# Second attention: mask rows inside its block, first buffers cleared and loaded in the state-space tail

### What is the reference?

```python
x = x + norm(attention1(norm(x)))       # causal, 16 heads of 8
x = x + norm(experts(norm(x)))          # top-1 of 8
x = x + norm(state_space(norm(x)))      # scan over 16 states
# fourth layer, on xn = norm(x):
q, k, v = heads(xn @ W_qkv)
sim = (unit(q_gate) * unit(q[:, 5:])).sum(-1).mean(-1)
sim = (sim - sim.min()) / (sim.max() - sim.min())      # over all four batches
pos = sim > 0.9
x_pos = softmax(q k / sqrt(8), keys: the first 5 and pos) v
x_neg = softmax(q k / sqrt(8), keys: the first 5 and not pos) v
out = first 5 rows: (x_pos + x_neg) / 2; other rows: x_pos if pos else x_neg
x = x + norm(out @ W_proj + b_proj)
```

### Which lines change?

- run_attention computes the limits and the mask rows at the start of its own block, when it runs the second attention; the block between the phases and its barrier are gone. The mask rows lie in W1's memory instead of work.
- The sync engine copies the mask rows of the first three groups straight from SBUF into their key and query buffers (48 transfers of one row, 16 per group), as soon as batch 0's rows are there; the stores of all mask rows to DRAM follow behind these.
- GpSimd clears the three key and three value buffers in the tail of the state-space phase, after its part of step 5 of the last unit.
- The sync engine loads the keys and queries of group 0 (first_load, 14 transfers) in that tail, ahead of the last unit's stores. ScalarE's queue loads those of groups 1 and 2 in the attention's block, after its mask rows.
- The state-space phase ends without a wait for its last stores; the sync engine waits for them ahead of group 2's step.

The diff, cut to its core:

```diff
@@ pe_max
-                if i == 0:
-                    pe.wait_ge(loaded[p], k * LOAD)
+                if i == 0 and NX and gi < NB:
+                    pe.wait_ge(x_loaded[p], 16 * 14)
+                    pe.wait_ge(x_masked[p], 16 * 4 * GH)
+                elif i == 0:
+                    pe.wait_ge(loaded[p], (k - 1 if NX else k) * LOAD)
...
                 if pr == "x":
-                    pe.wait_ge(s_xrows[p], 16 * GH)
@@ build
+        def limits(dve, d, lim_run):
...
@@ run_attention, sync
-                    for g in range(NB):
-                        sp.wait_ge(s_init[g], 1)
-                        t["sp_load"](sp, g, g)
-                        if NX:
-                            for j in range(GH):
-                                r = RT * (j % 2) + R_MASK
-                                sp.dma_start(x_cols(g, j)[r:r + 2, :], a["x_rows"]).then_inc(s_xrows[g], 16)
+                    if NX:
+                        sp.wait_ge(d["regs"], 1)
+                        for g in range(NB):
+                            for r in (0, RT):
+                                for k in range(2):
+                                    row = slice(r + R_MASK + k, r + R_MASK + k + 1)
+                                    src = mask_rows[RT + 32 * k:RT + 32 * k + 1, 0:S]
+                                    for i in range(2):
+                                        sp.dma_start(KP[g][row, i, :], src).then_inc(x_masked[g], 16)
+                                    src = mask_rows[32 * k:32 * k + 1, 0:S].rearrange("p (h n) -> p h n", h=2)
+                                    for j in (r // RT, r // RT + 2):
+                                        sp.dma_start(t["q_halves"](g, j)[row, :, :], src).then_inc(x_masked[g], 16)
+                        for b in range(0, B, 2):
+                            sp.wait_ge(d["regs"], b + 2)
...
+                        sp.wait_ge(d["stored"], 16 * 4 * (B // 2))
+                    else:
...
                     for g in range(GROUPS):
+                        if NX and g == 2:
+                            sp.wait_ge(c_stored, 16 * 2 * NS * 2 * B)
@@ run_attention, scalar
+                    if NX:
+                        for b in range(B):
...
+                        for g in range(1, NB):
+                            first_load(act, g)
@@ run_attention, vector
-                    nc.vector.memset(KP[0], 1.0).then_inc(s_init[0], 1)
+                    if NX:
+                        limits(dve, d, lim_run)
+                    else:
+                        nc.vector.memset(KP[0], 1.0).then_inc(s_init[0], 1)
@@ run_attention, gpsimd: the clears of KP, VP and ZEROS only if not NX
@@ state-space phase
+        def first_load(eng, g):
+            if g == 0:
+                eng.wait_ge(c_stored, 16 * 2 * NS * 2)
+            for r in (0, RT):
+                heads = scratch_k[g * GH + r // RT:(g + 1) * GH:2, 0:R_MASK, :].rearrange("i r n -> r i n")
+                eng.dma_start(KP[g][r:r + R_MASK, :, :], heads).then_inc(x_loaded[g], 16)
+                for j in (r // RT, r // RT + 2):
+                    src = scratch_q[g * GH + j, 0:R_MASK, :].rearrange("r (h n) -> r h n", h=2)
+                    dst = QF[g].rearrange("p (h n) -> p h n", h=2)[:, :, j * CH:(j + 1) * CH]
+                    eng.dma_start(dst[r:r + R_MASK, :, :], src).then_inc(x_loaded[g], 16)
+                    at = GH * CH + j * XQ
+                    eng.dma_start(QF[g][r:r + R_MASK, at:at + XQ], scratch_q[g * GH + j, 0:R_MASK, 0:XQ]).then_inc(x_loaded[g], 16)
+                    eng.dma_start(QF[g][r + R_MASK:r + HR, at:at + XQ], a["x_rows"]).then_inc(x_loaded[g], 16)
@@ state-space phase, sync
                 for t in (1, 2):
                     store(UN - 2, t)
+                sp.wait_ge(x_cleared, 3 * NB)
+                first_load(sp, 0)
                 for t in range(3):
                     store(UN - 1, t)
-                sp.wait_ge(c_stored, 16 * 2 * NS * UN)
@@ state-space phase, gpsimd
                 for k in range(DS):
                     post(UN - 1, k)
+                    if k == 5:
+                        pool.wait_ge(cs["y_sum"], CI * DS * UN)
+                        for p in range(NB):
+                            pool.memset(KP[p], 1.0).then_inc(x_cleared, 1)
+                        for p in range(NB):
+                            pool.memset(VP[p], 0.0).then_inc(x_cleared, 1)
+                            pool.wait_ge(x_cleared, NB + 2 * p + 1)
+                            pool.memset(VP[p][:, :, :, HD:2 * HD], 1.0).then_inc(x_cleared, 1)
                 late(UN - 1, 0)
@@ the block between the phases
-        mask_rows = work[:, 0:2, :].rearrange("p a n -> p (a n)").bitcast(BF16)
-        with nc.Block() as block:
-            @block.vector
-            def _(dve):
...
-                link(nc.vector.tensor_tensor(lim[:, 0:1], lim_run[0][:, 0:1], lim_run[1][:, 0:1], ALU.min))
...
-                for b in range(B):
-                    sims = h0[:, b * S:(b + 1) * S]
-                    link(nc.vector.tensor_scalar(sims, sims, lim[:, 0:1], lim[:, 3:4], ALU.subtract, ALU.mult))
-                    nc.vector.tensor_scalar(sims, sims, 0.9, None, ALU.is_gt).then_inc(d_sign, 1)
-            @block.scalar
-            def _(act):
-                for b in range(B):
-                    act.wait_ge(d_sign, b + 1)
-                    nc.scalar.activation(mask_rows[:, b * S:(b + 1) * S], h0[:, b * S:(b + 1) * S], ACT.Identity,
-                                         scale=col("mask_mul"), bias=col("mask_add")).then_inc(d_rows, 1)
-                    act.wait_ge(d_rows, b + 1)
-                    nc.scalar.activation(mask_rows[:, b * S:b * S + REG], h0[:, b * S:b * S + REG], ACT.Identity,
-                                         scale=0.0, bias=col("mask_reg")).then_inc(d_regs, 1)
-            @block.sync
-            def _(sp):
-                for b in range(0, B, 2):
-                    sp.wait_ge(d_regs, b + 2)
-                    for k, (dram, row) in enumerate(((scratch_q, R_MASK), (scratch_q, R_MASK + 1), (scratch_k, R_MASK),
-                                                     (scratch_k, R_MASK + 1))):
...
-                        sp.dma_start(dst, src).then_inc(d_stored, 16)
-                sp.wait_ge(d_stored, 16 * 4 * (B // 2))
-        end_phase()
         run_attention("e", False)
```

More of the change, by code:

```diff
@@ L396, in attention @@
             loaded = [sem(f"{tag}_loaded{p}") for p in range(NB)]
-            s_xrows = [sem(f"{tag}_xrows{p}") for p in range(NB)]
+            x_masked = [sem(f"{tag}_masked{p}") for p in range(NB)]
             m_rows = [[sem(f"{tag}_m_rows{unit}{p}") for p in range(NB)] for unit in range(UNITS)]
@@ L644, in attention, with link @@
             return dict(locals())
+        def limits(dve, d, lim_run):
+            lim = small[:, 0, 0:4]
+            count = [0]
+            def link(ins):
+                count[0] += 1
+                ins.then_inc(d["chain"], 1)
+                dve.wait_ge(d["chain"], count[0])
+            link(nc.vector.tensor_tensor(lim[:, 0:1], lim_run[0][:, 0:1], lim_run[1][:, 0:1], ALU.min))
+            link(nc.vector.tensor_tensor(lim[:, 1:2], lim_run[0][:, 1:2], lim_run[1][:, 1:2], ALU.max))
+            link(nc.vector.tensor_tensor(lim[:, 2:3], lim[:, 1:2], lim[:, 0:1], ALU.subtract))
+            link(nc.vector.reciprocal(lim[:, 3:4], lim[:, 2:3]))
+            for b in range(B):
+                sims = h0[:, b * S:(b + 1) * S]
+                link(nc.vector.tensor_scalar(sims, sims, lim[:, 0:1], lim[:, 3:4], ALU.subtract, ALU.mult))
+                nc.vector.tensor_scalar(sims, sims, 0.9, None, ALU.is_gt).then_inc(d["sign"], 1)
         def run_attention(tag, causal, loads=()):
@@ L653, in run_attention @@
             s_init = [sem(f"{tag}_init{p}") for p in range(NB)]
-            s_xrows = t["s_xrows"]
+            x_masked = t["x_masked"]
+            if NX:
+                d = {k: sem("d_" + k) for k in ("chain", "sign", "rows", "regs", "stored")}
+                mask_rows = w["W1"][:, :, :].rearrange("p e n -> p (e n)")[:, 0:2 * S].bitcast(BF16)
+            if NX:
+                assert QW == 2 * (GH * CH + GH * XQ)
             with nc.Block() as block:
@@ L659, in _ @@
                         sp.sem_inc(t["o_stored"][q], 16)
-                    for g in range(NB):
-                        sp.wait_ge(s_init[g], 1)
-                        t["sp_load"](sp, g, g)
-                        if NX:
-                            for j in range(GH):
-                                r = RT * (j % 2) + R_MASK
-                                sp.dma_start(x_cols(g, j)[r:r + 2, :], a["x_rows"]).then_inc(s_xrows[g], 16)
+                    if NX:
[12 more added lines that the diff above has]
+                            sp.wait_ge(d["regs"], b + 2)
+                            for k, (dram, row) in enumerate(((scratch_q, R_MASK), (scratch_q, R_MASK + 1), (scratch_k, R_MASK),
```

(70 more changed lines are left out.)

### What did one profiled run look like?

One profiled execution on the slowest core, in us unless ns is written; L12 is line 12 of the kernel. 1 busy time (PEld: TensorE's weight loads), 2 busy tenths in 40 slices (PEclk: granted clock), 3 DMA queues, 4 the chain that ended last, 5 costly groups with the idle time before them and its releaser, 6 DMA issues. The chain is left out here.

```text
span 2625.9 us, 37919 instructions
## 1 busy us (share of the span) xinstructions
PE 2101.3 (80%) x13707; PEld 813.3 (31%) x13707; DVE 1852.9 (71%) x2994; ACT 1490.5 (57%) x2123; POOL 657.1 (25%) x889
## 2 busy tenths in 40 slices
PE   4489999986989748477878878873899999999975
PEld 2133333332434438123323333320222222222212
DVE  3478888872646325168777787864899999999943
ACT  4326666665455426155455544532577777777774
POOL 0100000000000064457776677752000000000000
PEclk8669999998999869689888888885899999999996
DMA  4531111113000012111222222212010101010003
GB/s 122 155 115 61 48 45 61 48 32 115 0 0 0 0 53 63 29 57 61 77 75 62 65 78 75 81 56 71 7 44 25 43 25 43 26 42 27 28 25 87
DMA packets 126770, 139.63 MB, mean 53 GB/s; under 512 B 31160, under 2 KB 88344, under 8 KB 126240
## 3 DMA queue, kind: packets, MB, share of 16 engines
q1 hardware_dynamic: 124544, 133.10, 16.9%
q0 software_dynamic: 2048, 4.20, 0.5%
HBM read 82.81 MB, written 52.82 MB: 52 GB/s over the span
## 5 line engine op out<-in xcount | busy, mean ns | idle before, releaser
L607 DVE TENSOR_REDUCE m_cat<-ps 128x1 f32<-128x512 f32 (+3 forms) x1824 | 1041.5, 628 | 123.8 <-PE ps L486 72.9
L580 ACT ACTIVATE work<-ps 128x1024 f32<-128x1024 f32 (+3 forms) x896 | 785.5, 932 | 384.8 <-PE ps L516 223.4
L486 PE MATMUL ps<-work 50*128 50x512 bf16 (+3 forms) x1792 | 509.3, 376 | 142.3 <-DMA work<-scratch_q 61.6
L547 PE MATMUL ps<-work 128*32 128x512 f32 (+3 forms) x3584 | 439.5, 562 | 0.8 <-ACT work L580 0.5
L1926 POOL TENSOR_TENSOR work<-work 128x512 f32<-128x512 f32 x256 | 326.2, 1280 | 97.2 <-DVE work L1823 93.0
L486 PEld LDWEIGHTS ps<-work 50*128 50x128 bf16 x1792 | 134.0, 93 | 676.7 <-DVE m_cat L607 520.3
L516 PE MATMUL ps<-work 53*128 53x512 bf16 (+3 forms) x1792 | 283.3, 359 | 21.6 <-ACT work L580 14.0
L1573 PE MATMUL ps<-work,w_ident 128*128 128x512 f32 x512 | 275.8, 666 | 1.5 <-DVE w_W L1830 1.0
L1703 ACT ACTIVATE ps<-work,a_neg 128x512 f32<-128x512 f32 x256 | 174.5, 687 | 131.0 <-DVE work L1823 130.6
L628 POOL CAST m_parts<-m_neg 40x128 bf16<-40x128 f32 x48 | 13.7, 285 | 884.2 <-DVE m_neg L619 884.2
L1811 DVE TENSOR_TENSOR work<-work,ps 128x1024 f32<-128x1024 f32 x128 | 154.0, 1203 | 47.2 <-PE ps L1565 38.9
(11 more groups left out here) (298 smaller groups left out, 2494.3 us busy)
## 6 DMA issues: line engine op xcount, KB each, us to landing
work<-scratch_c SPq DMA_DIRECT2D x128, 256.0 KB, 3.2
scratch_o<-work SPq DMA_DIRECT2D x64, 256.0 KB, 2.2
work<-scratch_k SPq DMA_DIRECT2D x128, 100.0 KB
work<-scratch_q SPq DMA_DIRECT2D x128, 100.0 KB
scratch_q<-work SPq DMA_DIRECT2D x48, 128.0 KB, 2.4
scratch_k<-work SPq DMA_DIRECT2D x48, 128.0 KB, 2.4
scratch_q<-w_W SPq DMA_DIRECT2D x48, 128.0 KB, 2.8
scratch_k<-w_W SPq DMA_DIRECT2D x48, 128.0 KB, 2.7
```

The source lines that it names most:

```text
L486: mm = nc.tensor.matmul(dst2[par][:, 0:width], q_cols(p, 2 * pr + par, qt * P, P)[rows, :], KP[p][rows, pr, half * CH:half * CH + width], ...
L547: mm = nc.tensor.matmul(OB[32 * j:32 * j + 32, off:CH], VP[p][:, kc, j, :], src, start=(kc == 0), stop=(kc == lastk[qh]))
L580: nc.scalar.activation(EB[slot_at[n]][pr][:, :, off:CH], SB[pr][:, :, off:CH], ACT.Exp, scale=SCALE).then_inc(sems["exp_done"], 1)
L607: nc.vector.tensor_reduce(dst, SA[bank_at(gi, i, par) % 3][:, 0:width], AX.X, ALU.max).then_inc(sems["scores1_read"], 1)
```

### How fast was the old version?

| what | us |
|---|---|
| median of 3 runs | 2627.17 |
| lowest and highest | 2618.97 and 2627.64 |
| the profiled execution, its own time | 2627.72 |
| its span | 2625.9 |

### What happened to the run time?

Run time stayed within half a per cent, down by 0.42%.

The kernel after the change takes 2614.94 us (median of 9 runs, 2609.57 to 2616.93) against 2625.18 us (9 runs, 2616.33 to 2627.64). The ratio is 0.9958, with a 95% interval of 0.9944 to 0.9972.

A forecast was written before the change was run, and what follows sets the result against it. The prediction took the chain of transfers and barriers before the second attention's first score matmul as the bound. Rows ready at 1794.9, 4.6 us issue and 2.1 landing put that score 13.5 us earlier: 2613.7 us, range 2608 to 2621.

The forecast's parts named there:

- the gap is a chain and its loss moves the whole attention forward: Between state-space phase and second attention: transfers and barriers delay the first score matmul, at 1815.13; time saved advances the attention.
- the tail has room for clears and loads: State-space tail: GpSimd's six clears end by 1775.4, 14 load issues by 1782.7, last twelve stores up to 2 us late.
- the limits begin about 0.5 us earlier: Start of the second attention's limits: about 0.5 us earlier, since the last stores' landing is no longer waited for.
- 16 one-row transfers take 4.6 us to issue: Group 0's mask rows ahead of the first score: 4.6 us of issue, priced by x_rows issues (four in 1.15).
- the last one lands in 2.1 us: Group 0's mask-row transfers, after their issue by 1799.5: about 2.1 us to land, so landed at 1801.6.
- the loads of groups 1 and 2 on ScalarE's queue cost nothing: Second attention's block: these loads are needed far later, so nothing was charged for them.
- The sum: Gap before the second attention: rows ready at 1794.9, issued by 1799.5, landed at 1801.6; first score 13.5 us earlier.
- The danger named: Group 0's mask rows: 16 transfers in sequence take 34 us, first score about 1828.5, kernel about 2640; slower by over 0.5%: 0.05.

### Why was the prediction right on the time and wrong in the largest cost that it added?

The cause of the measured gain: the first score matmul of the second attention comes 7.9 us earlier, counted from the end of GpSimd's residual sum in the tail (50.40 us before; 42.48 and 42.23 in two executions of the changed kernel). Most of it is the way from batch 0's mask rows to that matmul, 12.57 us instead of 19.75: the mask rows of the first groups go from SBUF straight into their buffers, instead of through DRAM, a landing wait and a barrier, with a clear and a load behind these. With the clears and the first load put back behind the barrier, 5.1 us of the gain stayed. What the DRAM round trip, the landing and the barrier are worth one by one is not shown. The gain would be some 5 us larger if one engine did not issue 16 transfers of 0.63 us each ahead of that matmul.

- **That the gap is a chain and its loss moves the whole attention forward: right.** From the first score to the first transfer of the last stage the two kernels take 736.19 and 736.51 us.
- **That the tail has room for clears and loads: right.** They were forecast to end by 1782.7 counted as before; they ended at 1778.28 in an execution that was 2.45 us ahead, so at 1780.7. The last twelve stores were delayed by 0.3 us (their issue ends 23.70 us behind the residual sum, 23.44 before); up to 2 us of delay had been forecast.
- **That the limits begin about 0.5 us earlier, as the stores' landing is no longer waited for: too low.** They begin 25.47 us behind the residual sum against 26.72, so 1.25 earlier; from the end of the last store's issue to the limits it is 1.77 us instead of 3.28. Some 0.5 us of it was given back: from there to batch 0's mask rows 4.44 us pass instead of 3.93. VectorE's first three steps take 0.38, 0.30 and 0.30 us instead of 0.16 each, beside GpSimd's copies of the values, which now run at that moment. The rows are ready at 29.9 us; 30.2 had been forecast. The first of these steps before the change:

```profile
1791.45 0.16 DVE L1987 TENSOR_TENSOR small<-small 128x1 f32<-128x1 f32 x1 [7.84 <-PEq L96]
```

- **That 16 one-row transfers take 4.6 us to issue, by the price of the x_rows transfers (0.29 us each): wrong; this is the step that failed.** They took 10.0 us (1792.22 to 1802.27), 0.63 each. The x_rows transfers are two rows of 64 bytes from DRAM, the mask rows one row of 2 KB out of SBUF. With two rows in a transfer, eight took 4.6 us and the first score came at 37.4 us; with the 16 split over two queues it came at 37.1. So the cost is one per transfer, on the engine that issues it. The forecast for the first score was 36.9; it was 42.5, and 5.4 of the 5.6 us between are this term. A nearer price stood in the trace of the kernel before: 288 transfers from SBUF into one row of a query buffer (parts of the row maxima, 4.0 or 4.2 KB each in the second attention) have a median of 0.59 us of issue and 1.8 to landing. Sixteen at that price are an estimate of 9.4 us. Line 426 of the kernel before:

```profile
L426 SPq DMA_DIRECT2D work<-m_parts x288: 509/588/1845, 156.8 to 2526.2; - x144
...
DMA to landing us min/median/max: 1.7/1.8/3.1
```

- **That the last one lands in 2.1 us, and that the loads of groups 1 and 2 on ScalarE's queue cost nothing: too low by some 0.4 us together.** From the end of issue to the first score it was 2.49 us, and 2.25 in the second execution; these loads were in flight then, and the DMA engines moved 109 and 108 GB/s in that time. With two rows in a transfer it was 2.84 us at 112 GB/s. With the mask rows over two queues, where these loads start behind the first score, it was 1.32 us at 6 GB/s, and with the clears and the first load put back behind the barrier, where little of these loads moved at that moment, 1.39 at 20. So these loads probably cost about 1 us; no run takes them away alone.
- **The sum.** The forecast was 13.5 us, hence 2613.7; the stretch gave 7.9, which from the same 2627.17 makes 2619.3. That the median of 2614.94 lies so near the forecast is luck: 2.0 of the 4.4 us between are the starting point, as the kernel before has a median of 2625.18 over nine runs, and 2.3 lie outside the stretch. The last stage, unchanged code, took 71.9 to 74.6 us over six profiled executions, the short ones at a higher granted clock. The part ahead of the tail took 1764.7 before and 1756.8 to 1762.3 in the five executions of kernels with the new code behind it; whether any of that belongs to the change is not shown. The stretch is enough for the times: the first score came 7.9 and 8.2 us earlier with the change, 13.0 with two mask rows in a transfer, 13.3 with two queues and 5.1 with the clears and the first load put back, the ratios stand for 11, 8, 11, 15 and 1.6 us, and all five intervals hold the gain of the stretch.
- **The danger named, that the one-row transfers run one after another at their landing time (34 us, kernel slower): half of it happened.** They do stand in a row, but at 0.63 us of issue each, not at 2.1.

Of the two halves of the change, the mask rows inside the block carry more. With the clears and loads put back behind the barrier the first score came at 45.3 us: 5.1 of the gain stays, about 3 is lost. The mask rows' half was not undone alone.

### What carries over to other kernels?

Price a small transfer by a row of the same form, from wherever in the trace one stands, and not by the cheapest small one: issue on the sync engine took from 0.28 to 0.85 us around the first loads, and bytes did not order it. When transfers stand between a result and its first use, count them before their bytes, and join or spread them over queues. A move into idle time is worth only what it takes off the wait that ends last, here about 3 us of some 16 us of clears and loads.

### What did the runs show of the hardware that had not been expected?

Issue time depends on a transfer's form in a way that its size does not explain: 96 rows of 2 KB of keys took 0.34 us, 48 rows of 64 bytes 0.58, two rows of 64 bytes 0.28, one row of 2 KB out of SBUF 0.6, two such rows 0.52 to 0.59. What sets it was not settled.

A single row of 2 KB went out in about 18 packets, and with the second row in the transfer in 4 or 5, at nearly the same issue time.

From the end of issue of the last small transfer to the matmul that waited for it, 2.25 to 2.84 us passed where other loads moved 108 to 112 GB/s at the same time, and 1.32 and 1.39 us where 6 and 20 GB/s moved.

The length of the last stage, with unchanged code, went with the mean clock that TensorE was granted in it: 71.9 us at 0.71, 72.2 at 0.67, 73.6 to 74.6 at 0.64. These are mixes of the two levels, 0.5 (1.2 GHz) and 1.0 (2.4 GHz).

GpSimd's clears and VectorE's steps slow each other. With the clears beside the limits, VectorE's step of 0.81 us took 1.53 and 2.37, and three key clears took 6.38 us instead of 5.29. VectorE's limit steps on one column took 0.16 us beside these clears, but 0.30 to 0.38 beside GpSimd's copies of the values. The Trainium skill ("SBUF — State Buffer", SBUF: two separate sides) says that VectorE, in some of its modes, and GpSimd hold a shared pair of ports as an exclusive lock for a whole instruction. The trace agrees in that both are slowed at once; it does not show the lock itself.
